# Expert tiles read through a transposing DMA instead of TensorE transposes, one Trainium2 core

## The chip, the cores and the metric

The kernel runs on one core of one Trainium2 chip, in one launch. The metric is the device time of an execution in microseconds (us). Three executions of the kernel before took 2389.89, 2390.22 and 2393.09 us, median 2390.22.

## The reference, cut to what matters

A small vision tower: 32 images of 3 x 384 x 384 are cut into 16 x 16 patches, embedded into 256 features (576 tokens an image, 18,432 tokens in all), pass one layer of decayed attention, and then a mixture of six experts, of which each token uses two:

```python
rh = jax.nn.relu(features @ router_w1 + router_b1)
expert_logits = jax.nn.softmax(rh @ router_w2 + router_b2, axis=-1)
top_w, top_i = jax.lax.top_k(expert_logits, TOP_K)
routing_weights = jax.nn.softmax(top_w, axis=-1)
h1 = jax.nn.relu(jnp.einsum('bsd,edh->bseh', features, expert_w1) + expert_b1)
h2 = jax.nn.relu(jnp.einsum('bseh,ehf->bsef', h1, expert_w2) + expert_b2)
expert_out = jnp.einsum('bsef,efo->bseo', h2, expert_w3) + expert_b3
```

The two chosen outputs are weighted, summed and added to the token's row. All three expert matrices are 256 x 256. The change lies wholly in the stage that computes h1, h2 and expert_out.

## The kernel before, in words

**Two stages.** The first (up to about 1690 us) works on 16 pairs of images: embedding, attention, normalisation, routing. For each token it scatters one row of 264 words (`ROW`) into each of the two DRAM lists (`lists`, `expert_lists` in the profile) of the token's experts: words 0 to 127 are the 256 high halves in f16, words 128 to 255 the 256 low halves in f16 (a value is high + low), then the six gates, the token's number and a zero.

**The expert stage** runs over tiles of 512 rows (`BT`), each of one expert: 77 tiles, counted as (i, j) with j = 0 or 1 choosing one of two sets of buffers and semaphores. The helper `before_tile` gives the tile before, `tile_after` the one after. A table made at the start of the stage holds each tile's place in the lists and its expert; `entry` reads it into a register. Expert matrices lie in SBUF as high and low f16 halves, so each product is three products: high x high, high x low, low x high.

**What each engine does for a tile n, in program order** (every engine runs its own list, written out by hand; semaphores hold them together; a wait is met when the signal of the named tile has come):

- SP (`stage_b_sync`, lines 542 to 557): waits until tile n-2's transposes are done (`bt_done`) and its numbers copied (`num_ready`), then issues one DMA of 512 rows x 264 words into `rows_b[j]` (L553).
- TensorE (`stage_b_tensor`): `hidden(0, n)`, the first product, 12 matmuls of 512 columns at L598 into two banks (b_tr, b_rt in the profile); `transposes(n+1)`, 16 transposes of 128 x 128 f16 at L574 into the banks b_tok; `output(n-1)`, the third product, 24 matmuls of 256 columns at L613 into b_proj; `hidden(1, n)`, the second product, 12 matmuls at L598 into b_w and b_s.
- ScalarE (`stage_b_scalar`): `relu(0, n)`, two at L659, each as its bank is done; `copy_high(n+1)`, L650, the high half of the transposed rows from b_tok to `yt_b`; `relu(1, n)`, two; `weighted(n-1)`, four copies scaled by the gates at L668 into `og_b`, which wait until the adds of tile n-3 have landed.
- VectorE (`stage_b_vector`): `split(0, n)`, per half a cast at L760 and a subtraction at L762 that make the f16 high and low parts of h1, after which `hidden(1, n)` may start; `gates(n)`, L746 and L748, copies of gates and token numbers out of `rows_b`; `copy_low(n+1)`, L731; `out_bias(n-1)`, two at L771; `biases(n+1)`, L738; `split(1, n)`, the same two pairs for h2, which `output(n)` needs.
- POOL (`stage_b_pool`): four indirect DMAs (L826) that add 128 rows of `og_b` to `out_rows`; when the expert changes, it first waits until all the adds of the tile before have landed.

`yt_b`, the transposed rows, has one buffer; `rows_b` has two. The last tile, (38, 0), has no tile after it, so it runs without transposes and without the two copies. Tile 0's transposes stand before the loop.

Of the kernel before, what the change touches and what calls it, by code (L numbers as in the profile page):

```python
# [28 lines left out]
P = 128  # L29
# [5 lines left out]
D = 256  # L35
E = 6
# [169 lines left out]
def build(nc, x, tok_w, tok_b, decay, mix, wk, wv, wr, wo, rw1, rb1, rw2, rb2, ew1, eb1, ew2, eb2, ew3, eb3,  # L206
# [10 lines left out]
    with ctx:  # L217
# [234 lines left out]
        def halves(t):  # L452
            return t.bitcast(F16).rearrange("p (l c s) -> p l c s", l=2, c=2)
# [4 lines left out]
        mats_b = arena[:, 0:E * EW].bitcast(F16).rearrange("p (e w) -> p e w", e=E)  # L458
        rows_b = [carve(4 * ROW).rearrange("p (j w) -> p j w", j=4) for _ in range(2)]
        bias_b = [carve(EW - EW_B) for _ in range(2)]  # L460
        yt_b = halves(carve(2 * BT))
        hid = [carve(2 * BT).rearrange("p (f s) -> p f s", f=2) for _ in range(2)]
# [4 lines left out]
        gs_b = [carve(4) for _ in range(4)]  # L467
        bt_bank = b_tok
        hid_bank = [[b_tr, b_rt], [b_w, b_s]]
# [3 lines left out]
        last_tile = ((btiles - 1) // 2, (btiles - 1) % 2)  # L473
        rows_in = [sig(f"rows_in{j}", 1, 16) for j in range(2)]
        packs_in = sem("packages_in")
        bias_ready = [sig(f"bias_ready{j}", 1) for j in range(2)]
        num_ready = [sig(f"num_ready{j}", 1) for j in range(2)]
        bt_done = [sig(f"bt_done{j}", 1) for j in range(2)]
        yth_ready = [sig(f"yth_ready{j}", 1) for j in range(2)]
        ytl_ready = [sig(f"ytl_ready{j}", 1) for j in range(2)]  # L480
        hid_done = [[sig(f"hid{m}_done{j}", 2) for j in range(2)] for m in range(2)]
# [55 lines left out]
        def stage_b_sync(sp):  # L537

            sp.wait_ge(table_ready, 3)
            sp.wait_ge(dump_out, 32)  # L540
            for e in range(E):
                at = sp.value_load(tails[0:1, e:e + 1], min_val=0, max_val=dummy)
                sp.dma_start(lists[bass.ds(at, BT)], lists[dummy:dummy + BT]).then_inc(tails_out, 16)
            sp.wait_ge(tails_out, 16 * E)
            wait(sp, scat, pairs - 1)

            def body(i, half, e):
                for j in tiles_of(i):
                    at = entry(sp, 0, i, j)

                    wait(sp, bt_done[j], i - 1)
                    wait(sp, num_ready[j], i - 1)
                    sp.dma_start(rows_b[j], lists[bass.ds(at, BT)].rearrange("(j p) w -> p j w", p=P)).then_inc(  # L553
                        rows_in[j].sem, 16)

            tile_loop(sp, body)
            for j in range(2):
                wait(sp, adds_out[j], last_of(j))

        def stage_b_tensor(pe):  # L560
            mm = nc.tensor.matmul

            def transposes(i, j):

                wait(pe, rows_in[j], i)
                a, b = before_tile(i, j)
                wait(pe, yth_ready[b], a)
                wait(pe, ytl_ready[b], a)
                for l in range(2):
                    dst = bt_bank[l][:].bitcast(F16)  # L570
                    for c in range(2):
                        for t in range(4):
                            src = rows_b[j][:, t, l * P:(l + 1) * P].bitcast(F16)[:, c * P:(c + 1) * P]
                            last = nc.tensor.transpose(dst[:, c * BT + t * P:c * BT + (t + 1) * P], src, id16[:])  # L574
                last.then_inc(bt_done[j].sem, 1)

# [5 lines left out]
            def hidden(m, i, j, e):  # L582

                a, b = before_tile(i, j)
                if m == 0:
                    wait(pe, yth_ready[j], i)
                    wait(pe, ytl_ready[j], i)
                    src = yt_b
                else:
                    wait(pe, hidh_ready[0][j], i)  # L590
                    wait(pe, hidl_ready[0][j], i)
                    src = hid_b[0]
                for f in range(2):
                    wait(pe, hid_ready[m][b], a, f)
                    parts = [(matrix(e, m, lw, c, f * P, P), src[:, lx, c, :]) for c in range(2)
                             for lx, lw in ((0, 0), (0, 1), (1, 0))]
                    for n, (l, r) in enumerate(parts):
                        last = mm(hid_bank[m][f][:], l, r, start=(n == 0), stop=(n == 5))  # L598
                    last.then_inc(hid_done[m][j].sem, 1)
# [16 lines left out]
            def body(i, half, known):  # L616
# [3 lines left out]
                for j in tiles_of(i):  # L620
# [3 lines left out]
                    coming = entry(pe, 1, *after) if after else None  # L624
                    if after:
                        transposes(*after)
                    if exists(a):
# [10 lines left out]
            pe.wait_ge(packs_in, 16 * E)  # L638
            transposes(0, 0)
            tile_loop(pe, body)  # L640
            output(*last_tile, entry(pe, 1, *last_tile))

        def stage_b_scalar(act):
            f_ = nc.scalar.activation

            def copy_high(i, j):
                wait(act, bt_done[j], i)
                a, b = before_tile(i, j)
                wait(act, hid_done[0][b], a)
                f_(yt_b[:, 0], bt_bank[0][:].bitcast(F16).rearrange("p (c s) -> p c s", c=2),  # L650
                   ACT.Copy).then_inc(yth_ready[j].sem, 1)

# [19 lines left out]
            def body(i, half, e):  # L672
                for j in tiles_of(i):
                    a, b = before_tile(i, j)
                    relu(0, i, j)
                    if tile_after(i, j):
                        copy_high(*tile_after(i, j))
                    relu(1, i, j)
# [3 lines left out]
            wait(act, wkv_done, pairs - 1)  # L682
            copy_high(0, 0)
            tile_loop(act, body)
            weighted(*last_tile, last_tile[0] % 2)

        def stage_b_vector(dve):
# [38 lines left out]

            def copy_low(i, j):
                wait(dve, bt_done[j], i)
                a, b = before_tile(i, j)
                wait(dve, hid_done[0][b], a)  # L730
                v.tensor_copy(yt_b[:, 1], bt_bank[1][:].bitcast(F16).rearrange("p (c s) -> p c s", c=2)).then_inc(  # L731
                    ytl_ready[j].sem, 1)

            def biases(i, j, e):
# [6 lines left out]
            def gates(i, j, half, e):  # L741

                wait(dve, rows_in[j], i)
                wait(dve, adds_out[j], i - 2)
                n = slot(half, j)
                v.tensor_copy(gs_b[n], rows_b[j][:, :, bass.ds(e + D, 1)].rearrange("p j o -> p (j o)")).then_inc(  # L746
                    gs_ready[j].sem, 1)
                v.tensor_copy(num_b[n].bitcast(U32), rows_b[j][:, :, D + E].bitcast(U32)).then_inc(  # L748
                    num_ready[j].sem, 1)
# [25 lines left out]
            def body(i, half, e):  # L775
                this = entry(dve, 1, i, 0) if e is None else e
                for j in tiles_of(i):
# [3 lines left out]
                    after = tile_after(i, j)  # L781
                    if after:
                        copy_low(*after)
                    if exists(a):
# [12 lines left out]
            biases(0, 0, first)  # L797
            copy_low(0, 0)
            tile_loop(dve, body)
# [994 lines left out]
```

## Time and profile before

| quantity | value |
|---|---|
| median of three executions | 2390.22 us |
| profiled execution, its own time | 2394.99 us |
| its span | 2393.1 us |
| PE busy | 2134.2 us, 89% |
| PEld (weight loads) busy | 1668.3 us, 70% |
| DVE busy | 1698.4 us, 71% |
| ACT busy | 1158.8 us, 48% |
| POOL busy | 1440.9 us, 60% |
| first transposes of the expert stage | at 1692.16 us |

PE is TensorE's matmuls, PEld its weight loads, DVE is VectorE, ACT is ScalarE, POOL is GpSimd, SP the engine that only issues DMAs here. Busy shares are means over the whole span, over both stages; the expert stage is some 700 us of it. In a timeline a row is a run of instructions of one line: start, busy time (the modelled end of a matmul reaches beyond the start of the next one, so the step from start to start is the cost), and in brackets the idle time of the engine before it with what ended it. DMA shares are those of the core's 16 DMA engines.

### The profile page before, as it was taken

The numbers are of one execution on the slowest core, as the hardware profiler recorded it, in microseconds if no ns is written. First come the engines' busy times: TensorE is split into PE (matmuls) and PEld (weight loads), VectorE is DVE, ScalarE is ACT, GpSimd is POOL, SyncE is SP. The second block draws the span as 40 slices with busy tenths as digits, with TensorE's granted clock in tenths as the row PEclk, the third lists the DMA queues.
The fourth block names the chain that finished last, engine by engine and source line by source line (L and its number), as shares of the span: only waits on it lengthen the run. The fifth ranks groups of instructions, "written<-read, shape, count | busy, mean of one in ns | idle before, by whom it ended". The sixth has DMA issues, their size and how long they took to land. (4 is left out here: it accounts for less than half of the span.)

```text
span 2393.1 us, 49523 instructions
## 1 busy us (share of the span) xinstructions
PE 2134.2 (89%) x13792; PEld 1668.3 (70%) x13793; DVE 1698.4 (71%) x4108; ACT 1158.8 (48%) x2367; POOL 1440.9 (60%) x1412
## 2 busy tenths in 40 slices
PE   1699999999999899999999989873699999999996
PEld 1588887887888778878878878651466666666664
DVE  5257877777777768768778777663487777777775
ACT  2235355354453453544544635521366666666664
POOL 0225657557557476575575565742377777777776
PEclk9799999999999999999999989985899999999998
DMA  8844535436336344353373351311477667676665
GB/s 250 202 79 96 141 77 139 115 72 170 102 77 173 85 98 125 77 154 105 73 178 99 79 142 52 138 55 37 137 125 124 121 117 123 123 124 123 124 118 81
DMA packets 207344, 276.90 MB, mean 116 GB/s; under 512 B 17857, under 2 KB 195778, under 8 KB 207042
## 3 DMA queue, kind: packets, MB, share of 16 engines
q1 hardware_dynamic: 149058, 196.49, 32.3%
q0 software_dynamic: 58176, 79.34, 18.6%
q14 instruction: 89, 0.73, 0.1%
q8 instruction: 21, 0.34, 0.1%
HBM read 170.61 MB, written 108.39 MB: 117 GB/s over the span
## 5 line engine op out<-in xcount | busy, mean ns | idle before, releaser
L981 PE MATMUL b_tok<-embed_w,arena 96*128 96x256 f32 (+1 forms) x2304 | 579.6, 410 | 60.3 <-DMA arena<-in_x 51.9
L826 POOL DMA_INDIRECT out_rows<-kv,arena x308 | 500.3, 1624 | 201.7 <-ACT kv L668 104.1
L981 PEld LDWEIGHTS b_tok<-embed_w,arena 96*128 96x128 f32 (+1 forms) x2304 | 539.1, 308 | 77.4 <-issue 54.4
L1718 POOL DMA_INDIRECT expert_lists<-row,posu x288 | 296.0, 1028 | 150.5 <-issue 93.4
L1401 DVE RECIPROCAL gate<-gate 128x288 f32<-128x288 f32 x128 | 246.6, 1937 | 0.5
L1077 PE MATMUL b_w<-dec,kv 128*128 128x288 f32 (+9 forms) x1024 | 242.4, 371 | 1.4 <-DVE gate L1407 1.4
L1684 POOL TENSOR_TENSOR rwl<-gate,rwh 128x288 f16<-128x288 f32 x128 | 97.7, 768 | 222.3 <-ACT rwh L1233 221.9
L1077 PEld LDWEIGHTS b_w<-dec,kv 128*128 128x128 f32 (+1 forms) x1024 | 174.9, 191 | 69.5 <-issue 44.3
L760 DVE CAST k<-arena 128x512 f16<-128x512 f32 x308 | 135.3, 439 | 123.5 <-ACT arena L659 116.6
L762 DVE TENSOR_TENSOR k<-arena,k 128x512 f16<-128x512 f32 x308 | 213.4, 693 | 10.6
L613 PE MATMUL b_proj<-arena,k 128*128 x1848 | 215.9, 274 | 2.3 <-DVE k L760 2.3
L1323 DVE SCALAR_TENSOR_TENSOR xf<-diff,mixs,y1t 128x384 f32<-128x384 f32 x288 | 203.4, 756 | 18.8 <-POOL diff L1665 15.5
L613 PEld LDWEIGHTS b_proj<-arena,k 128*128 128x128 f16 x1848 | 178.2, 98 | 22.9 <-issue 2.8
L1678 POOL TENSOR_TENSOR xl<-xf,xh 128x768 f16<-128x768 f32 x96 | 160.7, 1680 | 48.9 <-ACT xh L1212 48.2
L1165 ACT ACTIVATE y<-h,nm,rs 128x256 f32 (+1 forms) x144 | 80.6, 592 | 181.7 <-POOL nm L1695 175.2
L659 ACT ACTIVATE arena<-b_w,arena,un 128x512 f32<-128x512 f32 x77 | 59.9, 777 | 218.8 <-issue 187.5
L998 PE MATMUL b_proj<-wh,xh 128*128 128x256 f16 x576 | 159.1, 276 | 1.1
L998 PE MATMUL b_proj<-wl,xh 128*128 128x256 f16 x576 | 159.0, 276 | 0.0
L998 PE MATMUL b_proj<-wh,xl 128*128 128x256 f16 x576 | 158.9, 276 | 0.0
L1212 ACT ACTIVATE xh<-xf 128x768 f16<-128x768 f32 x144 | 120.6, 838 | 70.4 <-DVE xf L1323 57.3
L1301 DVE BATCH_NORM_STATS2 st<-h 128x6 f32 (+1 forms) x144 | 57.5, 419 | 133.0 <-ACT h L1158 114.8
L1415 DVE SCALAR_TENSOR_TENSOR h<-b_proj,un,h 128x256 f32 (+1 forms) x144 | 63.7, 467 | 114.2 <-PE b_proj L998 58.4
(246 smaller groups left out, 4501.1 us busy)
## 6 DMA issues: line engine op xcount, KB each, us to landing
arena<-in_x SPq DMA_DIRECT2D x96, 576.0 KB, 7.8
arena<-in_x SPq DMA_DIRECT2D x96, 564.0 KB, 14.1
arena<-expert_lists SPq DMA_DIRECT2D x77, 528.0 KB, 4.5
out_rows<-h SPq DMA_DIRECT2D x144, 128.0 KB, 7.5
arena<-expert_packages SPq DMA_DIRECT2D x6, 898.0 KB, 9.0
out_rows<-kv,arena POOLq DMA_INDIRECT x308
arena<-in_ew SPq DMA_DIRECT2D x18, 256.0 KB, 5.9
expert_lists<-row,posu POOLq DMA_INDIRECT x288, 5.0
```

The lines of the kernel that those rows point to most:

```text
L613: last = mm(dst, l, r, start=(n == 0), stop=(n == 5))
L760: v.tensor_copy(hid_b[m][:, 0, f, :], hid[m][:, f, :]).then_inc(hidh_ready[m][j].sem, 1)
L762: v.tensor_tensor(hid_b[m][:, 1, f, :], hid[m][:, f, :], hid_b[m][:, 0, f, :], ALU.subtract).then_inc(hidl_ready[m][j].sem, 1)
L826: nc.gpsimd.indirect_dma_start(out, bass.IndirectOffsetOnAxis(ap=num_b[slot(half, j)][:, t:t + 1].bitcast(U32), axis=0), og_b[j][:, t, :], ...
L981: last = mm(bank_[:, 0:D], arena[0:rows, a:a + (P - 1) * PATCH + 1:PATCH], embed_w[0:rows, j, :], start=(j == 0), stop=(j == QS - 1))
L998: last = mm(dst, l, r, start=(i == 0), stop=(i == len(parts) - 1))
L1077: last = mm(b_w[:, lo:HALF], kv[p0:p0 + size, t, fs], dec[p0:p0 + size, s0:s0 + HALF - lo], start=(i == 0), stop=(i == top))
L1212: f(xh[:, i, :, group_slot(n)], xf[:, m % 2], ACT.Copy).then_inc(xh_ready.sem, 1)
L1323: last = v.scalar_tensor_tensor(out_of(g, xf[:, n % 2, c, :]), out_of(g, diff[:, c, :]), mixs[:, i, c:c + 1], at(g, c, 0), ALU.mult, ALU.add)
L1401: v.reciprocal(dst, dst).then_inc(inv_ready.sem, 1)
L1678: g_.tensor_tensor(xl[:, i, :, group_slot(n)], xf[:, (3 * n + i) % 2], xh[:, i, :, group_slot(n)], ALU.subtract).then_inc(xl_pool.sem, 1)
L1718: g_.indirect_dma_start(lists, bass.IndirectOffsetOnAxis(ap=posu[:, i, n:n + 1], axis=0), row[:, n, :], None).then_inc(scat.sem, 16)
```

## The change

Rows arrive already transposed. SP issues, per tile, one transposing DMA of the first 256 words of each of the 512 rows (512 f16 values, 1,024 bytes) straight into `yt_b[j]`, laid out as 128 partitions x 4 column groups (high and low, two halves each) x 512 rows, and one plain DMA of the last 8 words of each row (32 bytes) into a new buffer `tail_b[j]`. `yt_b` has two buffers now. The transposing DMA waits for `hid_done[0][j]` of tile n-2 (its first product is done with the buffer), the DMA of the tails, behind it on SP, for `num_ready[j]` of tile n-2. The function `transposes`, the copies `copy_high` and `copy_low` and their three pairs of semaphores are gone; `hidden(0, n)` waits for `rows_in`, `gates` for `tails_in`.

```diff
-        rows_b = [carve(4 * ROW).rearrange("p (j w) -> p j w", j=4) for _ in range(2)]
+        yt_b = [halves(carve(2 * BT)) for _ in range(2)]
+        tail_b = [carve(4 * (ROW - D)).rearrange("p (j w) -> p j w", j=4) for _ in range(2)]
         bias_b = [carve(EW - EW_B) for _ in range(2)]
-        yt_b = halves(carve(2 * BT))
...
@@ stage_b_sync
-                    wait(sp, bt_done[j], i - 1)
+                    wait(sp, hid_done[0][j], i - 1)
+                    sp.dma_start_transpose(yt_b[j].rearrange("p l c s -> p (l c) s"),
+                                           lists[bass.ds(at, BT)].bitcast(F16)[:, 0:2 * D]).then_inc(
+                        rows_in[j].sem, 16)
                     wait(sp, num_ready[j], i - 1)
-                    sp.dma_start(rows_b[j], lists[bass.ds(at, BT)].rearrange("(j p) w -> p j w", p=P)).then_inc(
-                        rows_in[j].sem, 16)
+                    sp.dma_start(tail_b[j], lists[bass.ds(at, BT), D:ROW].rearrange("(j p) w -> p j w", p=P)).then_inc(
+                        tails_in[j].sem, 16)
@@ stage_b_tensor
-            def transposes(i, j):
-
-                wait(pe, rows_in[j], i)
-                a, b = before_tile(i, j)
-                wait(pe, yth_ready[b], a)
-                wait(pe, ytl_ready[b], a)
-                for l in range(2):
-                    dst = bt_bank[l][:].bitcast(F16)
-                    for c in range(2):
-                        for t in range(4):
-                            src = rows_b[j][:, t, l * P:(l + 1) * P].bitcast(F16)[:, c * P:(c + 1) * P]
-                            last = nc.tensor.transpose(dst[:, c * BT + t * P:c * BT + (t + 1) * P], src, id16[:])
-                last.then_inc(bt_done[j].sem, 1)
...
                 if m == 0:
-                    wait(pe, yth_ready[j], i)
-                    wait(pe, ytl_ready[j], i)
-                    src = yt_b
+                    wait(pe, rows_in[j], i)
+                    src = yt_b[j]
...
-                    if after:
-                        transposes(*after)
@@ stage_b_scalar
-            def copy_high(i, j):
-                wait(act, bt_done[j], i)
-                a, b = before_tile(i, j)
-                wait(act, hid_done[0][b], a)
-                f_(yt_b[:, 0], bt_bank[0][:].bitcast(F16).rearrange("p (c s) -> p c s", c=2),
-                   ACT.Copy).then_inc(yth_ready[j].sem, 1)
...
-                    if tile_after(i, j):
-                        copy_high(*tile_after(i, j))
@@ stage_b_vector
-            def copy_low(i, j):
-                wait(dve, bt_done[j], i)
-                a, b = before_tile(i, j)
-                wait(dve, hid_done[0][b], a)
-                v.tensor_copy(yt_b[:, 1], bt_bank[1][:].bitcast(F16).rearrange("p (c s) -> p c s", c=2)).then_inc(
-                    ytl_ready[j].sem, 1)
...
-                wait(dve, rows_in[j], i)
+                wait(dve, tails_in[j], i)
                 wait(dve, adds_out[j], i - 2)
                 n = slot(half, j)
-                v.tensor_copy(gs_b[n], rows_b[j][:, :, bass.ds(e + D, 1)].rearrange("p j o -> p (j o)")).then_inc(
+                v.tensor_copy(gs_b[n], tail_b[j][:, :, bass.ds(e, 1)].rearrange("p j o -> p (j o)")).then_inc(
                     gs_ready[j].sem, 1)
-                v.tensor_copy(num_b[n].bitcast(U32), rows_b[j][:, :, D + E].bitcast(U32)).then_inc(
+                v.tensor_copy(num_b[n].bitcast(U32), tail_b[j][:, :, E].bitcast(U32)).then_inc(
                     num_ready[j].sem, 1)
...
-                    if after:
-                        copy_low(*after)
```

## Rows read from the trace of the kernel before

**Rows 1.** Windows of 100 us: engine (x) busy us each, PEclk, DMA share, GB/s

```profile
1800.00:1900.00 100.00, 99.87 (x733) 63.68 (x732) 77.70 (x159) 63.08 (x107) 73.61 (x46) 1.00 0.70 125
```

**Rows 2.** Timeline, one steady tile: start us, us, engine, line, op, tiles

```profile
1806.94 1.46 PE L598 MATMUL b_w<-k,arena 128*128 128x512 f16 x6
...
1809.53 1.46 PE L598 MATMUL b_tr<-arena 128*128 128x512 f16 x6
1809.73 0.78 ACT L659 ACTIVATE arena<-b_s,arena,un 128x512 f32<-128x512 f32 x1 [0.47 <-PE b_s L598]
...
1810.41 1.70 ACT L668 ACTIVATE kv<-arena 128x256 f32<-128x256 f32 x4
...
1812.00 0.77 ACT L659 ACTIVATE arena<-b_tr,arena,un 128x512 f32<-128x512 f32 x1
1812.12 1.06 PE L574 MATMUL b_tok<-id,arena 128*128 128x128 f16 x16
...
1813.01 2.78 PE L613 MATMUL b_proj<-arena,k 128*128 x24
...
1813.33 1.01 ACT L650 ACTIVATE arena<-b_tok 128x1024 f16<-128x1024 f16 x1
...
1814.33 0.69 DVE L762 TENSOR_TENSOR k<-arena,k 128x512 f16<-128x512 f32 x1
...
1815.08 0.68 DVE L731 COPY arena<-b_tok 128x1024 f16<-128x1024 f16 x1
...
1815.63 1.46 PE L598 MATMUL b_w<-k,arena 128*128 128x512 f16 x6
```

**Rows 3.** Timeline, the last tile, which no transposes follow

```profile
2356.88 1.46 PE L598 MATMUL b_w<-k,arena 128*128 128x512 f16 x6
...
2359.47 1.46 PE L598 MATMUL b_tr<-arena 128*128 128x512 f16 x6
...
2362.06 2.78 PE L613 MATMUL b_proj<-arena,k 128*128 x24
...
2364.26 0.69 DVE L762 TENSOR_TENSOR k<-arena,k 128x512 f16<-128x512 f32 x1
...
2365.16 1.47 PE L598 MATMUL b_w<-k,arena 128*128 128x512 f16 x6 [0.32 <-issue]
```

**Rows 4.** Timeline of POOL: catching up (first and last of 20), then steady

```profile
1755.46 1.63 POOL L826 DMA_INDIRECT out_rows<-kv,arena  x1 [3.13 <-issue]
...
1792.09 1.67 POOL L826 DMA_INDIRECT out_rows<-kv,arena  x1 [0.30 <-issue]
...
1811.70 1.61 POOL L826 DMA_INDIRECT out_rows<-kv,arena  x1 [1.29 <-ACT kv L668]
```

**Rows 5.** DMA queues and issues from 1750 to 2350 us

```profile
q0 software_dynamic: 39772, 36.21, 49.2%
q1 hardware_dynamic: 36020, 36.89, 20.3%
...
arena<-expert_lists SPq DMA_DIRECT2D x69, 528.0 KB, 4.6
```

**Rows 6.** DMA in 24 to 24.5, then 25.5 to 26 us

```profile
DMA packets 182, 0.18 MB, mean 350 GB/s; under 512 B 11, under 2 KB 182, under 8 KB 182
...
q1 hardware_dynamic: 182, 0.18, 111.1%
...
DMA packets 257, 0.18 MB, mean 369 GB/s; under 512 B 153, under 2 KB 243, under 8 KB 257
...
q1 hardware_dynamic: 257, 0.18, 126.9%
```

**Rows 7.** One tile, 1806.6 to 1815.3 us: DMA busy tenths in 40 slices

```profile
DMA  0009689999999999994098399500000009799920
```

**Rows 8.** Timeline, start of the expert stage

```profile
1692.16 1.87 PE L574 MATMUL b_tok<-id,arena 128*128 128x128 f16 x16 [34.41 <-DMA arena<-expert_lists]
...
1695.30 2.74 PE L598 MATMUL b_tr<-arena 128*128 128x512 f16 x6 [1.26 <-ACT arena L650]
```

More of the change, by code:

```diff
@@ L467, in build @@
         gs_b = [carve(4) for _ in range(4)]
-        bt_bank = b_tok
         hid_bank = [[b_tr, b_rt], [b_w, b_s]]
@@ L474, in build @@
         rows_in = [sig(f"rows_in{j}", 1, 16) for j in range(2)]
+        tails_in = [sig(f"tails_in{j}", 1, 16) for j in range(2)]
         packs_in = sem("packages_in")
@@ L477, in build @@
         num_ready = [sig(f"num_ready{j}", 1) for j in range(2)]
-        bt_done = [sig(f"bt_done{j}", 1) for j in range(2)]
-        yth_ready = [sig(f"yth_ready{j}", 1) for j in range(2)]
-        ytl_ready = [sig(f"ytl_ready{j}", 1) for j in range(2)]
         hid_done = [[sig(f"hid{m}_done{j}", 2) for j in range(2)] for m in range(2)]
@@ L638, in stage_b_tensor @@
             pe.wait_ge(packs_in, 16 * E)
-            transposes(0, 0)
             tile_loop(pe, body)
@@ L682, in stage_b_scalar @@
             wait(act, wkv_done, pairs - 1)
-            copy_high(0, 0)
             tile_loop(act, body)
@@ L797, in stage_b_vector @@
             biases(0, 0, first)
-            copy_low(0, 0)
             tile_loop(dve, body)
```

## The prediction

> **What bounds the kernel now.** I read the busy shares first, then the stage that the change touches by windows, then one tile of it by the timeline. In the expert stage TensorE is busy for 99.87 of 100 us at a granted clock of 1.00, its 2.4 GHz level, while VectorE, ScalarE and POOL have 22 to 37 us to spare and the DMA engines stand at 0.70 [rows 1]. So TensorE sets the pace, and the timeline tells by what: from one start of the second product to the next, 1806.94 to 1815.63, a tile takes 8.69 us [rows 2]. In it the second product takes 2.59 (to 1809.53), the first product 2.59 (to 1812.12), the transposes 0.89 (to 1813.01), the third product 2.62 (to 1815.63). These fill the 8.69. No other stage is touched.
>
> **What the change removes.** 16 transposes per tile, a step of 0.89 us on the engine that sets the pace. TensorE's own work falls to 8.69 - 0.89 = 7.80 us a tile. Off the path go ScalarE's copy of 1.01 us and VectorE's of 0.68 [rows 2]; both engines waited anyway.
>
> **What is late next.** The reader should follow the loop that runs beside TensorE. Let X be the moment the second product of tile n-1 ends, 1809.53. ScalarE does the relu of its second half at X+0.20, the four weighted copies from X+0.88, the relu of the first product at X+2.47; VectorE then splits, and its last subtraction ends at 1814.33 + 0.69 = X+5.49 [rows 2]. Only then may the second product of tile n start. Today it starts at X+6.10, since the transposes stand in between: 0.61 of cover. Nothing in this loop is among the removed copies (the high copy comes behind the relus, the low copy behind the split), so its length stays. With the transposes gone TensorE would be ready at X+5.21, before the loop is.
>
> The trace shows this very case once: the last tile has no transposes and no copies. There the third product starts at 2362.06, right where the first product ends; the subtraction ends at 2364.95, 5.48 behind X = 2359.47; the second product starts at 2365.16, X+5.69 [rows 3]. From 2356.88 to 2365.16 are 8.28 us. So a tile falls from 8.69 to 8.28, by 0.41 and not by 0.89. The bounds of the gain are these two; I take the lower one, because the row is the changed order itself. 76 tiles lose transposes inside the loop: 76 x 0.41 = 31.2 us.
>
> **POOL** comes next. Catching up after an expert change it did 19 steps in 1792.09 - 1755.46 = 36.63 us, 1.93 each, 7.71 for a tile's four adds; in the steady tile it waits for ScalarE (idle 1.29 before the first add) [rows 4]. 7.71 lies below 8.28, so it costs nothing, but of the 0.98 us by which it caught up per tile 0.57 are left; after each of the five expert changes (some 3.1 us of idle) it needs some five tiles instead of three. Its lag is covered by the two buffers of `og_b`.
>
> **What it adds: the DMAs.** SP issues two DMAs in place of one per tile and is otherwise idle. Per tile today the adds take 49.2% x 8.69 = 4.28 us of every DMA engine, the row loads 20.3% x 8.69 = 1.76 us; a load lands 4.6 us after its issue [rows 5]. The transposing DMA isn't in this trace. Lower bound, by bytes: 512 of 528 KB, 1.71 us. It must break each row of 1,024 bytes into four column groups of 256, so up to 2,048 pieces in place of 512. The nearest rows for small pieces: two half-microseconds with the same 0.18 MB, in which 182 packets show 111.1% of the 16 engines and 257 packets 126.9% [rows 6]. 75 more packets cost 15.8% x 0.5 x 16 = 1.26 us, 17 ns each. That gives 1.71 + 1,536 x 0.017 / 16 = 3.34, and for the 512 pieces of 32 bytes of the tails 512 x 0.017 / 16 = 0.54: 3.9 us. Upper bound: each of the 2,048 pieces costs what a whole row costs now, 4 x 1.76 + 0.54 = 7.6 us. I take 3.9, because rows 6 differ in just the thing that changes, the number of packets. With the adds that is 8.2 us in a tile of 8.28. It fits, barely. Today the engines stand still in 12 of 40 slices of a tile and are full in 20 [rows 7], so there is room, but not much.
>
> The time to land has more cover: issued when the first product of tile n-2 ends, it must be there when that of tile n starts, 2 x 8.28 - 2.59 = 14.0 us later; 4.6 us scaled by 3.9 / 1.76 is 10.2. Behind the new wait on SP stands only the tail's DMA, needed by VectorE's copies of gates; were it late, `out_bias`, `biases` and the split of h2 behind it would be late too, but it has more than a period. Today's load goes out only after VectorE's copies of gates, behind the split; the transposing DMA waits for TensorE alone and goes out about 3 us earlier in the tile, so the moved wait costs nothing.
>
> The Trainium skill speaks against the change here: VectorE: DVE Perf Modes, section "The three transpose paths", gives 1309 ns for a 128 x 128 block by DMA and 390 ns by TensorE. By that figure 16 blocks one after the other would take 20.9 us a tile, an estimate from that page, and the sum would become a loss. No row here shows such a block. The same notes' DMA: Bandwidth & Descriptors, section "Latency and other measured facts", gives 261 GB/s for one transposing kernel, an estimate of 2.0 us for 512 KB, and the sum above would stand.
>
> **Start and end.** The first product starts 3.14 us after the first transposes, 1692.16 to 1695.30 [rows 8]; that gap goes, a later landing of the first transposing DMA takes its place. Bounds: 3.1 us gained to some 4 lost; I take 0. The end (the last adds) follows the last tile unchanged.
>
> **Sum.** The profiled execution took 2395.0 us: 2395.0 - 31.2 = 2363.8. It stands 4.8 above the median of the three; the same step on the median gives 2390.2 - 31.2 = **2359.0**.
>
> **The rivals.**
> - A. The whole 0.89 is gained: 2390.2 - 76 x 0.89 = 2322.6. For it: TensorE is full. Against: the last tile and the loop's 5.49. Chance 0.04.
> - B. The DMA engines become the bound, **slower**. Place: the 16 engines, shared by the adds and the transposing DMA. It decides from 8.69 - 4.28 = 4.4 us of engine time for rows and tails on, only 0.5 above my 3.9. At the upper bound a tile is 4.28 + 7.6 = 11.9 us, 3.2 more than now: 2390 + 76 x 3.2 = 2633. Half way, at 5.75, a tile is 10.0 and the time 2490. For it: engines full in half the slices, and a transfer whose pieces must meet in one block may wait for the slowest engine, which is busy with adds. Against: small packets cost 17 ns in rows 6. Chance 0.28.
> - C. The transposing DMA works one column group after the other, each costing a landing as of today's load: 4 x 4.6 = 18.4 us a tile, slower by 76 x 9.7 = 738, so 3128. For it no row speaks; against it, that a load's 528 KB land in 4.6 all together. The Trainium skill's VectorE: DVE Perf Modes, by the figure above, would be this rival, with 76 x (20.9 - 8.69) = 928 us, 3318, as an estimate from its figure. Chance 0.08.
> - D. Between: DMA waits eat the gain, a tile takes 8.63 to 8.75, no change: 2390. Chance 0.08.
>
> **The numbers.** My forecast has 0.52 and covers tiles of 8.1 to 8.6 us, 2345 to 2385. Faster (by over 0.2%, 4.8 us, about what a measurement of this kernel can tell from no change) is the forecast and A, 0.56; within it D, 0.08; slower B and C, 0.36. The forecast's own range, with the start's bounds, is 2335 to 2385. The range leaves out A (0.04), C (0.08) and the top of B (0.07), so it runs from 2335 to 2560.
>
> **What would show it.** Right: starts of the second product 8.28 apart; TensorE with an idle of some 0.5 us before it that ends on VectorE's subtraction; ScalarE's and VectorE's chain as before; POOL's idle before a tile's first add down from 1.29 to some 0.9; the DMA share up from 0.70 to over 0.85; the landing of the transposing DMA below 14 us. Wrong: TensorE idle ahead of the first product (b_tr) with the DMA as releaser, spaced by the landing (B, C); adds that land late, seen as ScalarE's weighted copies waiting for the DMA; a loop shorter than 5.69 (A). In B the DMA share would be near 1.0; in C it would be low and the time long all the same.

## The result, and the profile after

The changed kernel took 2372.5 us, median of four executions (2369.0 to 2375.5), against 2390.6 us before; the ratio is 0.992, with an interval of 0.9906 to 0.9933. So it is faster by 0.8%, about 18 us, in the direction and range that were forecast, with some 60% of the forecast gain. The profiled execution spans 2367.3 us. Where the 31 us of the forecast went, and why only 18 arrived, is the subject of what follows.

One stretch of the expert stage by windows (columns as in [rows 1]):

```profile
1800.00:1900.00 100.00, 95.28 (x576) 56.01 (x575) 74.25 (x156) 53.48 (x97) 81.89 (x48) 1.00 0.86 126
```

TensorE is no longer full: 95.28 us of 100, still at a granted clock of 1.00, its 2.4 GHz level. The DMA engines are at 0.86 (0.70 before).

The timeline of one steady tile, the partner of [rows 2] (start, us, engine, line, operation, tiles; in brackets the idle time ahead and what ended it):

```profile
1804.76 1.47 PE L583 MATMUL b_w<-k,arena 128*128 128x512 f16 x6 [0.32 <-issue]
...
1807.36 1.46 PE L583 MATMUL b_tr<-arena 128*128 128x512 f16 x6
1807.56 0.78 ACT L634 ACTIVATE arena<-b_s,arena,un 128x512 f32<-128x512 f32 x1 [0.47 <-PE b_s L583]
...
1808.23 1.69 ACT L643 ACTIVATE kv<-arena 128x256 f32<-128x256 f32 x4
...
1808.89 0.69 DVE L727 TENSOR_TENSOR k<-arena,k 128x512 f16<-128x512 f32 x1
1808.94 2.19 POOL L788 DMA_INDIRECT out_rows<-kv,arena  x1 [0.30 <-ACT kv L643]
...
1809.83 0.76 ACT L634 ACTIVATE arena<-b_tr,arena,un 128x512 f32<-128x512 f32 x1
1809.95 2.78 PE L598 MATMUL b_proj<-arena,k 128*128 x24
...
1811.09 0.69 DVE L727 TENSOR_TENSOR k<-arena,k 128x512 f16<-128x512 f32 x1
1811.44 1.77 POOL L788 DMA_INDIRECT out_rows<-kv,arena  x1 [0.30 <-issue]
...
1812.15 0.69 DVE L727 TENSOR_TENSOR k<-arena,k 128x512 f16<-128x512 f32 x1
...
1813.05 1.47 PE L583 MATMUL b_w<-k,arena 128*128 128x512 f16 x6 [0.32 <-issue]
...
1813.52 1.55 POOL L788 DMA_INDIRECT out_rows<-kv,arena  x1 [0.31 <-issue]
...
1815.38 1.55 POOL L788 DMA_INDIRECT out_rows<-kv,arena  x1 [0.30 <-issue]
...
1815.87 0.69 DVE L727 TENSOR_TENSOR k<-arena,k 128x512 f16<-128x512 f32 x1
...
1817.23 2.19 POOL L788 DMA_INDIRECT out_rows<-kv,arena  x1 [0.30 <-ACT kv L643]
```

The second product starts at 1804.76 and 1813.05: 8.29 us, forecast 8.28. With X = 1807.36 the last subtraction ends at 1812.15 + 0.69 = X+5.48 and the second product starts at X+5.69, both to the hundredth as in [rows 3], and the third product starts with no gap behind the first. The reader should then look at POOL, the four rows L788 that start at 1811.44, 1813.52, 1815.38 and 1817.23. The first comes 3.2 us behind the start of its tile's weighted copies (1808.23), not 1.3 as in [rows 2, 4], and POOL's idle ahead of every add is only 0.30. Its four adds take all of the 8.29.

What ScalarE and SP waited for from 1700 us to the end (us in total, times, longest):

```profile
ACT kv L643 <- DMA out_rows<-kv,arena: 11.0, 9, 3.5
```

```profile
SPq L549 <- PE b_rt L583: 282.6, 73, 5.4
SPq L553 <- DVE arena L713: 41.3, 63, 2.4
```

ScalarE's weighted copies (L643) now wait for adds to land, nine times; before, never. The queues of the DMA engines from 1750 to 2350 us, the partner of [rows 5]:

```profile
q0 software_dynamic: 41047, 37.38, 49.4%
q1 hardware_dynamic: 177317, 36.77, 35.3%
```

And the start of the stage, the partner of [rows 8]:

```profile
1679.79 2.06 SPq L549 DMA_TRANSPOSE arena<-expert_lists  x1
...
1684.05 2.74 PE L583 MATMUL b_tr<-arena 128*128 128x512 f16 x6 [34.59 <-DMA arena<-expert_lists]
```

To compare executions I take the expert stage by three parts: from SP's issue of the first tile's load to the first start of the second product; the 76 steps from there to its last start; and from there to the end of the span.

| | before | after |
|---|---|---|
| issue of the first load | 1688.21 | 1679.79 |
| to the first start of the second product | 13.9 | 10.7 |
| 76 steps, sum | 663.1 | 647.1 |
| the median step | 8.69 | 8.29 |
| sum beyond 76 median steps | 2.7 | 17.1 |
| from the last start to the end | 27.9 | 29.7 |
| **stage: first issue to end** | **704.9** | **687.5** |

The stage gains 17.4 us: 76 x 0.40 = 30.4 and 3.2 at the start are gained, 14.4 are lost in steps longer than the median and 1.8 at the end. So a part of the 18 us comes from the start, which the forecast put at nothing. The other 8.4 us between the two spans lie ahead of the first issue, in the stage that the change doesn't touch, and vary from execution to execution. From here on executions are compared by the stage.

The long steps stand behind expert changes. This is the first of them in the trace of the changed kernel: POOL's adds, ScalarE's weighted copies, and the second product.

```profile
1740.35 1.55 POOL L788 DMA_INDIRECT out_rows<-kv,arena  x1 [0.30 <-issue]
...
1746.28 1.75 POOL L788 DMA_INDIRECT out_rows<-kv,arena  x1 [4.37 <-issue]
...
1750.85 1.47 PE L583 MATMUL b_w<-k,arena 128*128 128x512 f16 x6 [0.32 <-issue]
...
1754.24 1.58 POOL L788 DMA_INDIRECT out_rows<-kv,arena  x1 [0.30 <-issue]
...
1756.12 1.55 POOL L788 DMA_INDIRECT out_rows<-kv,arena  x1 [0.30 <-issue]
1756.22 1.70 ACT L643 ACTIVATE kv<-arena 128x256 f32<-128x256 f32 x4 [1.80 <-DMA out_rows<-kv,arena]
...
1761.26 2.08 PE L583 MATMUL b_w<-k,arena 128*128 128x512 f16 x6 [2.44 <-DVE k L725]
```

POOL stands still for 4.37 us until all adds of the old expert have landed (3.13 before, [rows 4]). Two tiles on, ScalarE is held for 1.80 us in front of its copies, because a buffer of `og_b` is still being read; relu 0 and the split stand behind the copies, and the second product starts 10.41 us after the one before (1750.85 to 1761.26). The forecast's sentence that the two buffers cover POOL's lag is wrong. Two questions: why is POOL so late, and is it the buffers, the DMA traffic or POOL itself that costs the 14 us?

### The profile page after: what moved, and what is told of

It reads as the page before. It is cut to its first block and busy times, and to the rows that moved or that the text cites. A ratio compares the mean times of both kernels' runs of the same rounds, so it can differ in the third digit from the quotient of the medians.

```text
span 2367.3 us, 46681 instructions
## 1 busy us (share of the span) xinstructions
PE 2068.3 (87%) x12560; PEld 1590.7 (67%) x12561; DVE 1666.1 (70%) x4031; ACT 1087.6 (46%) x2290; POOL 1471.9 (62%) x1412
## 5 line engine op out<-in xcount | busy, mean ns | idle before, releaser
L788 POOL DMA_INDIRECT out_rows<-kv,arena x308 | 532.7, 1729 | 152.0 <-issue 104.6
L943 PE MATMUL b_tok<-embed_w,arena 96*128 96x256 f32 (+1 forms) x2304 | 568.5, 404 | 59.9 <-DMA arena<-in_x 52.2
L943 PEld LDWEIGHTS b_tok<-embed_w,arena 96*128 96x128 f32 (+1 forms) x2304 | 532.6, 307 | 71.8 <-issue 53.9
L727 DVE TENSOR_TENSOR k<-arena,k 128x512 f16<-128x512 f32 x308 | 213.4, 693 | 10.6
L583 PE MATMUL b_tr<-arena 128*128 128x512 f16 x462 | 113.6, 382 | 37.8 <-DMA arena<-expert_lists 34.6
```

Source lines behind the costliest of these rows:

```text
L727: v.tensor_tensor(hid_b[m][:, 1, f, :], hid[m][:, f, :], hid_b[m][:, 0, f, :], ALU.subtract).then_inc(hidl_ready[m][j].sem, 1)
L788: nc.gpsimd.indirect_dma_start(out, bass.IndirectOffsetOnAxis(ap=num_b[slot(half, j)][:, t:t + 1].bitcast(U32), axis=0), og_b[j][:, t, :], ...
L943: last = mm(bank_[:, 0:D], arena[0:rows, a:a + (P - 1) * PATCH + 1:PATCH], embed_w[0:rows, j, :], start=(j == 0), stop=(j == QS - 1))
```

## The experiments

All stand on the changed kernel unless said otherwise. The loop over tiles was unrolled for four more bodies (one more round of four) ahead of the loop where the edit needed it (e1, e4, e5, p2, p5, c1, c2); that leaves a steady tile as it is.

| run | median, us | ratio, 95% interval | median step | 76 steps | stage | mean add |
|---|---|---|---|---|---|---|
| before | 2390.6 | | 8.69 | 663.1 | 704.9 | 1.62 |
| after | 2372.5 | 0.9920 (0.9906 to 0.9933) | 8.29 | 647.1 | 687.5 | 1.73 |
| e1, four buffers | 2370.6 | 0.9918 (0.9898 to 0.9939) | 8.29 | 635.4 | 684.2 | 1.72 |
| e3, plain load | 2370.0 | 0.9913 (0.9890 to 0.9937) | 8.29 | 644.0 | 686.2 | 1.73 |
| e4, copies moved | 2351.7 | 0.9833 (0.9806 to 0.9861) | 7.80 | 618.7 | 663.6 | 1.65 |
| e5, e4 with e1 | 2352.4 | 0.9840 (0.9817 to 0.9863) | 7.80 | 617.5 | 666.8 | 1.64 |
| p1, one SBUF input | 2359.0 | 0.9865 (0.9846 to 0.9884) | 8.29 | 634.9 | 673.6 | 1.57 |
| p2, hidden rows in PSUM | 2348.3 | 0.9815 (0.9794 to 0.9836) | 7.93 | 617.6 | 660.6 | 1.55 |
| p3, copies put back | 2371.9 | 0.9917 (0.9898 to 0.9937) | 8.29 | 645.0 | 687.7 | 1.74 |
| p4, small pieces | 2375.1 | 0.9933 (0.9913 to 0.9952) | 8.29 | 646.8 | 688.0 | 1.73 |
| p5, e4 on e3 | 2346.4 | 0.9809 (0.9779 to 0.9840) | 7.80 | 614.2 | 660.8 | 1.64 |
| c1, before with e4's edit | 2391.9 | 0.9998 (0.9985 to 1.0010) | 8.69 | 660.2 | 704.2 | 1.59 |
| c2, before with e1's edit | 2394.9 | 1.0015 (1.0001 to 1.0028) | 8.69 | 662.8 | 706.8 | 1.62 |

The ratio is to the kernel before on the same chip; steps, stage and the mean duration of POOL's adds are from the profiled execution. e1, e4, e5, c1 and c2 compute everything. e3 and p1 to p5 load the rows by a plain DMA in place of the transposing one, so they leave the transposition out; p1 also leaves out the true low halves of h1 and h2.

**e1: is it the two buffers?**

```diff
-        og_b = [... kv_flat ... for i in range(2)]
+        og_b = [... for t in (kv_flat, gate_flat) for i in range(2)]
-                wait(act, adds_out[j], i - 1)
+                landed(act, off - 2, j)
```

(`landed` waits on the semaphore of the tile's own buffer, of which there are four now; POOL waits on three of them at an expert change.)

> The changed kernel with four buffers og_b (and a semaphore each) for the weighted rows instead of two; ScalarE's weighted copies then wait for the adds of tile n-4, not n-2. Theory 1: the steady tile of 8.29 us is as predicted, and what is missing of the gain is lost after the expert changes, where POOL falls behind and ScalarE's copies wait for adds to land (11.0 us in 9 waits). Then those waits vanish, the 76 steps of the second product shrink from 647 to some 634 us, and the time from 2372 to about 2359. Theory 2 (rival): the loss comes from the transposing DMA landing late or from DMA traffic slowing TensorE's loop itself. Then four buffers change nothing: 2372.

Measured: the 76 steps fell to 635.4, as expected, and ScalarE's wait for adds is gone. But from the last second product to the end it now takes 38.2 us, not 29.7. The stage gained 3.3 us of the 13, and the median, 2370.6, can't be told from the changed kernel's. So the buffers were where TensorE's delay came from, but TensorE doesn't set the end: POOL does. With more buffers TensorE runs ahead and POOL finishes where it did. POOL's lag behind the weighted copies, 1.3 us in steady tiles before, settles at 7.1 or 9.0 here and stays there until the next expert change, though its pace in [rows 4] should make up 0.57 a tile. Theory 1 names a true wait and the wrong cause.

**e3: is it the traffic of the transposing DMA?**

```diff
-                    sp.dma_start_transpose(yt_b[j].rearrange("p l c s -> p (l c) s"), ...)
+                    sp.dma_start(yt_b[j].rearrange("p l c s -> p (l c) s"),
+                                 lists[bass.ds(at, BT)].bitcast(F16)[:, 0:2 * D].rearrange(
+                                     "(j p) w -> p j w", p=P)).then_inc(rows_in[j].sem, 16)
```

> The changed kernel with a plain DMA of the same 512 x 1024 bytes into the same buffers in place of the transposing one; the transposition is left out of the computation. Contention theory: the 2,048 small pieces of the transposing DMA slow the landing of the adds (idle at an expert change 4.4 us, 3.1 before), so with the plain DMA the idle returns to about 3.1 to 3.3, ScalarE's waits for the adds mostly vanish, the DMA share falls from 0.86 to 0.72, and the time is some 10 us lower, 2362. Rival: the shorter tile alone makes the two buffers too few; then the waits stay and the time stays at 2370 to 2374.

Measured: the share of the loads in the engines from 1750 to 2330 us fell from 36.5% to 27.5% (the rows are under p4), and POOL's idle at the five expert changes from 4.37, 4.09, 3.60, 4.29, 4.23 us to 3.10, 4.67, 3.31, 3.31, 3.30. The 76 steps are 3.1 us shorter, but the stage only 1.3, and the median 2370.0 is not told from 2372.5. The contention theory foresaw 10 us. With the plain load POOL waits 0.3 to 1.3 us less at four changes and 0.6 more at one; the traffic isn't the 14 us. As the plain load leaves the rest as it was, it also serves as the base of p1 to p5.

**What holds POOL.** The steady tile above has the answer. An undisturbed add takes 1.55 us. The one at 1817.23 takes 2.19, and its partner a tile earlier starts at 1808.94, 0.05 us into a subtraction of VectorE (L727, 1808.89 to 1809.58): 0.64 of the subtraction were left, and 1.55 + 0.64 = 2.19. The one at 1811.44 starts 0.35 into another (1811.09 to 1811.78): 0.34 left, 1.77 us, 0.22 longer than undisturbed. The subtraction has two inputs in SBUF. Over the stage the adds that start with 0.30 to 0.38 left take 1.76 to 1.79 us, those with 0.64 or 0.65 left 2.07 to 2.23. In the stretch from 1760 to 2330 us the adds of 2.0 us or more number 68 of 270 in the changed kernel and 4 of 263 before. If such an add is held until the subtraction is over, POOL can fall into step: a lag of 3.2 or 5.3 us puts one or two adds of every tile onto a subtraction, four adds then last exactly a tile, and the lag stays. The Trainium skill, Advanced Engine Details and Errata, section "GPSIMD Details", says that POOL shares a read and a write interface with VectorE and conflicts with its instructions in a 2-port performance mode or with two SBUF inputs; by the second condition the trace agrees (1.77 and 2.19 us against 1.55).

**p1: take the conflict away.** A constant bank of PSUM, free since the transposes left, stands in for one of the two SBUF inputs.

```diff
-                    v.tensor_tensor(hid_b[m][:, 1, f, :], hid[m][:, f, :], hid_b[m][:, 0, f, :],
+                    v.tensor_tensor(hid_b[m][:, 1, f, :], b_tok[0][:], hid_b[m][:, 0, f, :],
                                     ALU.subtract).then_inc(hidl_ready[m][j].sem, 1)
```

> On the plain-load variant (e3): the first input of VectorE's four subtractions per tile comes from a PSUM bank of zeros instead of SBUF; this leaves the true low half out of the computation, besides the transposition. Theory 3: an add of POOL that would start while a subtraction with two SBUF inputs runs is held until it ends (adds of 2.07 and 2.19 us begin 0.05 us into such a subtraction), so POOL falls into step with the tile at a lag of 3.2 or 5.3 us behind ScalarE and does not catch up as the sum assumed. Then all adds take 1.55 to 1.6, POOL's lag returns to 1.3 between expert changes, the 76 steps shrink from 644 towards 635 us and the time from 2370 to about 2363. Rival: the longer adds come from the DMA queues or from ScalarE's copies; then 2.19 stays and so does the time.

Adds, copies and subtractions of one steady tile of p1, from its timeline (columns as above):

```profile
1808.40 1.69 ACT L643 ACTIVATE kv<-arena 128x256 f32<-128x256 f32 x4
...
1809.00 0.69 DVE L727 TENSOR_TENSOR k<-b_tok,k 128x512 f16<-128x512 f32 x1
1809.69 1.61 POOL L789 DMA_INDIRECT out_rows<-kv,arena  x1 [1.04 <-ACT kv L643]
...
1811.26 0.69 DVE L727 TENSOR_TENSOR k<-b_tok,k 128x512 f16<-128x512 f32 x1
1811.61 1.56 POOL L789 DMA_INDIRECT out_rows<-kv,arena  x1 [0.30 <-issue]
...
1812.32 0.69 DVE L727 TENSOR_TENSOR k<-b_tok,k 128x512 f16<-128x512 f32 x1
...
1813.47 1.55 POOL L789 DMA_INDIRECT out_rows<-kv,arena  x1 [0.30 <-issue]
...
1815.33 1.55 POOL L789 DMA_INDIRECT out_rows<-kv,arena  x1 [0.30 <-issue]
...
1816.04 0.69 DVE L727 TENSOR_TENSOR k<-b_tok,k 128x512 f16<-128x512 f32 x1
```

The same kernel also shows the phase that costs 2.19 us in the changed kernel, and another one:

```profile
1858.81 0.69 DVE L727 TENSOR_TENSOR k<-b_tok,k 128x512 f16<-128x512 f32 x1
1858.86 1.55 POOL L789 DMA_INDIRECT out_rows<-kv,arena  x1 [0.30 <-ACT kv L643]
...
1860.61 0.43 DVE L725 CAST k<-arena 128x512 f16<-128x512 f32 x1 [1.11 <-ACT arena L634]
1860.72 1.75 POOL L789 DMA_INDIRECT out_rows<-kv,arena  x1 [0.31 <-issue]
```

The add at 1858.86 starts 0.05 us into a subtraction, with 0.64 left, and takes 1.55. Of the 90 adds of the stage that start inside a subtraction none takes over 1.61; in e3 there are 145, up to 2.23. The add at 1860.72 starts inside a cast of VectorE, which reads and writes SBUF, with 0.32 left, and takes 1.75. So such casts hold an add too, but only five adds of this stage start with 0.24 us or more of a cast left (1.67 to 1.75), and p1 leaves the casts as they are.

The subtractions still take 0.69 us, and the tile is still 8.29; of the steady tile only POOL has changed. Its adds in the tile above last 1.55 to 1.61 (none of the stage is above 1.75), its first add follows the copies by 1.3 (1808.40 to 1809.69), and it is idle for 1.04 in front of it. After the second expert change the lag goes 3.3, 2.5, 1.8, 1.3 and after the later ones about the same: three tiles. The stage is 673.6 us, 31.3 less than before, and the median 2359.0, 11 us below e3. Theory 3 holds; its numbers were on the cautious side. That 2359.0 is to the tenth the time forecast for the whole change is chance: p1's 31.3 us are 28.2 of steps, 3.2 at the start and 0.1 lost at the end, the forecast's 31.2 were steps alone, and p1 doesn't transpose.

**p3: did the removed copies count?**

```diff
                     relu(0, i, j)
+                    if tile_after(i, j):
+                        f_(dummy_b[j], b_tok[0][:, 0:D]..., ACT.Copy)
...
                     after = tile_after(i, j)
+                    if after:
+                        v.tensor_copy(dummy_b[2 + j], b_tok[1][:, 0:D]...)
```

> On the plain-load variant: the two removed copies put back as dummies of the same size out of PSUM (ScalarE 1.0 us behind relu 0, VectorE 0.68 behind the gates). If, as predicted, the copies lay beside the path, the steady tile stays 8.29 and the time 2368 to 2374. Rival: part of the gain came from the copies; then the tile goes up towards 8.4 to 8.7.

Measured: a step of 8.29 and 2371.9 us, 1.9 above e3 with intervals that nearly coincide. The copies were beside the path, as the prediction priced them.

**p4: what do small pieces cost?**

```diff
-                    sp.dma_start(yt_b[j]..., lists[bass.ds(at, BT)]...)
+                    rows = lists[bass.ds(at, BT)].bitcast(F16)[:, 0:2 * D].rearrange("(t p) w -> t p w", p=P)
+                    for t in range(4):
+                        sp.dma_start(yt_b[j].rearrange("p l c s -> p (l c) s")[:, :, t * P:(t + 1) * P],
+                                     rows[t].rearrange("p (g w) -> p g w", g=4)).then_inc(rows_in[j].sem, 16)
```

> The plain-load variant with each row written as four pieces of 256 bytes (2,048 pieces a tile, in four DMAs of 128 rows; the transposition is left out). Piece theory: the transposing DMA costs what its pieces cost; then the loads' share of the engines rises from 27.5% to about the 35% of the changed kernel, adds land later at an expert change (3.3 to 4.2), and the time is that of the changed kernel, 2372. Rival: the crossbar costs something of its own; then this share stays below 31%, and the plain variant's 2370 stays. By rows 6 of before (17 ns for a piece) 1,536 more pieces are 1.6 us of engine time, 20% of a tile, so up to 47%: that would say that the estimate in the prediction was right for plain pieces.

The queue of the loads from 1750 to 2330 us in e3 and in p4 (packets, MB, share of the engines):

```profile
q1 hardware_dynamic: 72814, 37.26, 27.5%
```

```profile
q1 hardware_dynamic: 179520, 36.79, 33.4%
```

107,000 more packets take 33.4 - 27.5 = 5.9% of 16 x 580 us, 548 us: 5.1 ns each. The prediction's 17 ns, out of [rows 6], was three times too much. The changed kernel over the same stretch:

```profile
q1 hardware_dynamic: 177317, 36.77, 36.5%
```

That is as many packets as p4's, within 2%, and 3.1 points more. Of the 9.0 points between e3 and the changed kernel the small pieces make 5.9, so the piece theory stands for the larger part. The other 3.1 points, 3.1% x 580 us / 68 tiles = 0.26 us a tile, are at most what the transposing itself costs. The times of p4, the changed kernel and e3 aren't told apart.

**e4, e5, p2, p5: what sets the 8.29?** If it is the row of relu 1, weighted copies, relu 0 and split, taking the copies out of the row must shorten the tile.

```diff
                     relu(0, i, j)
+                    if exists(i - 1):
+                        weighted(i - 1, j, 1 - half)
                     relu(1, i, j)
-                    if exists(a):
-                        weighted(a, b, half if j else 1 - half)
```

> The changed kernel with ScalarE's weighted copies of tile n-2 put between relu 0 and relu 1 of tile n (before: those of tile n-1 behind relu 1). Loop theory: the 8.29 us come from relu 1, weighted copies, relu 0 and the split in a row; taking the copies out of the row lets a steady tile fall to 7.8 us (TensorE) or 7.7 (POOL), and with the expert changes, which POOL can then no longer make up, 77 x 7.71 + 5 x 4.1 = 614 us for the stage instead of 647: about 2340. Rival: something else (the DMA traffic at 0.86, or the semaphore round between engines) sets 8.29; then the tile stays at 8.29 and the time at 2372.

> Both edits together: copies of tile n-2 between the relus, and four buffers. Loop theory with POOL as the next bound: POOL is then busy or in a change's wait all the time, so the four buffers add little: 2335 to 2340. If instead the two buffers are what costs time in the moved version, this one is 10 us or more below it.

Measured: the steady tile is 7.80 in both, TensorE's own work as the prediction summed it, and e4 takes 2351.7 us, a ratio of 0.983. The loop theory holds. The total fell short of 2340 by 12, and here is why (waits of e4 from 1720 to 2330 us):

```profile
ACT kv L646 <- DMA out_rows<-kv,arena: 61.5, 37, 5.9
...
DVE arena L714 <- DMA out_rows<-kv,arena: 20.3, 15, 4.8
```

ScalarE waits 61.5 us for adds, and the copies of gates on VectorE 20.3: POOL, at 1.65 us an add and a tile of 7.8, is the bound now, and some steps grow to 13.8 us. More buffers don't help (e5 2352.4). ScalarE's waits for adds are gone there, but VectorE's copies of gates, which need the adds of tile n-4 landed, wait for them 28.0 us (same stretch), and steps still grow to 12.7:

```profile
DVE arena L735 <- DMA out_rows<-gate,arena: 16.0, 6, 4.7
...
DVE arena L735 <- DMA out_rows<-kv,arena: 12.0, 5, 4.7
```

> On the plain-load variant (the transposition is left out of the computation, the rest is whole): copies of tile n-2 between the relus, as in e4, and the hidden rows kept in the two PSUM banks that the transposes left free, so that casts and subtractions read PSUM and the subtractions have one SBUF input. Theory 3 with TensorE as the bound: tile 7.80, POOL at 1.55 to 1.6 an add, 7.45 a tile, so it makes up 0.35 a tile; 5 to 10 us below e4's 2351: 2343. Against: a cast out of PSUM takes some 0.65 in place of 0.43, which lengthens relu, split and second product by up to 0.5; if that is more than the slack, a tile is 7.9 to 8.1 and the time 2350 to 2365.

p2 has e4's order on the plain load and keeps the hidden rows in the two freed banks. There is one set of them for h1 and h2, so a relu of one now waits for the split of the other:

```diff
-                    wait(act, hidl_ready[m][b], a, f)
+                    if m:
+                        wait(act, hidl_ready[0][j], i, f)
+                    else:
+                        wait(act, hidl_ready[1][b], a, f)
-                    f_(hid[m][:, f, :], hid_bank[m][f][:], ACT.Relu, ...)
+                    f_(b_tok[f][:], hid_bank[m][f][:], ACT.Relu, ...)
-                    v.tensor_copy(hid_b[m][:, 0, f, :], hid[m][:, f, :])
+                    v.tensor_copy(hid_b[m][:, 0, f, :], b_tok[f][:])
...
-                    v.tensor_tensor(hid_b[m][:, 1, f, :], hid[m][:, f, :], ...)
+                    v.tensor_tensor(hid_b[m][:, 1, f, :], b_tok[f][:], ...)
```

Its adds are at 1.55, the mean of the stage, and none is above 1.62, so with the casts out of SBUF too nothing holds POOL; its lag shrinks by some 0.5 us a tile after an expert change, back to 1.3. But the tile is 7.93. The casts take 0.68 us out of PSUM against 0.43, and the relus have the new wait; which of the two makes the 0.13 isn't separated. 2348.3 us, where 2343 was expected.

> The plain-load variant with the copies of tile n-2 between the relus and the hidden rows in SBUF: the partner of p2 (2348.3, a tile of 7.93 with casts out of PSUM). Theory 3: with two SBUF inputs POOL takes 7.7 to 8 a tile and ScalarE waits for adds as in e4, a tile of 7.80 in between, and the time is some 3 us above p2, 2351. If the held adds cost nothing in this order, it is below p2 by 76 x 0.13 = 10 us, 2338.

p5 took 2346.4, 2 us below its partner p2, with intervals that overlap by most of their width. My expectation of 3 above was a miss: the two prices (a held POOL in p5, the longer tile in p2) come out about equal. So in this order p2's edit wins nothing.

**c1 and c2: the same edits on the kernel before.**

> The kernel before (with TensorE's transposes) with the edit of e4: weighted copies of tile n-2 between the relus. It should do nothing here: TensorE fills the tile of 8.69 us and the loop through ScalarE has 0.61 to spare, so a tile stays 8.69 and the time within 3 us of 2390. Rival: the loop already costs before; then the tile falls below 8.69.

> The kernel before with the four buffers of e1. ScalarE's copies never wait for adds in its trace, and POOL's lag behind them is back at 1.3 us a few tiles after each expert change, so nothing changes: a tile of 8.69, within 3 us of 2390. Rival: the buffers help by themselves, by 5 us or more.

Ratios 0.9998 and 1.0015: c1 is no change, and c2 is barely above one, by some 3.6 us (interval 1.0001 to 1.0028), a little more than the 3 expected; where they are, I didn't settle. The edit of e4 that is worth 20 us on the changed kernel is worth nothing on the one before. TensorE filled its tile, as the prediction read it.

## Why the prediction was right, and where it was wrong

- **TensorE sets the pace before.** Right: c1 changes nothing and c2 gains nothing, and the tile stays at 8.69 in both.
- **The gain is 0.41 a tile, not 0.89, since relu, copies, relu and split are late next.** Right: 8.29 against 8.28, X+5.48 and X+5.69 as read from the last tile. e4 shows the loop to be the cause, p3, on the plain load, that the copies were beside it. 76 steps give 30.4 us; forecast 31.2. Rival A falls. The mean step with its losses, 8.51, lies in the forecast's 8.1 to 8.6 and below rival D's 8.63 to 8.75, by little.
- **The start is worth 0.** Too low by 3.2 us, at the bound of 3.1 that was given: the first tile's rows are used 4.26 us after their issue (1679.79 to 1684.05). Before, the plain load was issued at 1688.21 and used by the transposes at 1692.16 [rows 8], 3.95 us after its issue. The plain load of e3 takes 3.93. So the transposing DMA's rows are in use 0.3 us later, and the gap of 3.14 is gone. These 3.2 us hide a part of what the next step lost: in the steps and at the end alone the stage gained 14.2.
- **POOL costs nothing.** This is the step that failed. It was priced by its pace while catching up, 7.71 a tile in [rows 4], and this pace was taken to hold at any phase against VectorE. In the changed kernel POOL is held by the subtractions at a lag of 3.2 or 5.3 us, where four adds take 8.29, and makes up nothing. Expert changes then meet a POOL that is already late; the buffers run out; steps of 9 to 10.4 us follow, 14.4 us in all, and the end comes 1.8 later. "Some five tiles" to recover became never. p1, which differs from e3 in that conflict alone, has a stage shorter by 12.6 us (686.2 to 673.6) and steps of 634.9 in place of 644.0.
- **The DMA engines have room.** Right, with a wrong size. Rows and tails took 36.5% of 580 us for 68 tiles, 3.1 us a tile, not 3.9, since a small packet costs 5 ns and not 17. The share rose from 0.70 to 0.86. Rival B had the chance of 0.28 mostly from that price; its break-even of 4.4 us wasn't near.
- **Rival C** and the figure of 1309 ns for a 128 x 128 block (the Trainium skill, VectorE: DVE Perf Modes, "The three transpose paths"): the first product, which waits for all sixteen blocks, started 4.26 us after the issue, at most 0.27 us a block. For one block by itself the page may hold; no run here shows it. The measurement decides for a transfer of sixteen.
- **What the profile would show**: TensorE idle of 0.32 ahead of the second product (0.5 foreseen), DMA share 0.86 (over 0.85). Wrong: POOL's idle ahead of a tile's first add, 0.9 foreseen and 0.30 found. And ScalarE's copies waiting for adds was named as a sign of a DMA bound; it was a sign of POOL.

What would have shown it beforehand: in the steady tile before, POOL's second add takes 1.77 and the others 1.56 to 1.61, and the 1.77 starts inside a subtraction:

```profile
1813.26 0.69 DVE L762 TENSOR_TENSOR k<-arena,k 128x512 f16<-128x512 f32 x1
...
1813.62 1.77 POOL L826 DMA_INDIRECT out_rows<-kv,arena  x1 [0.30 <-issue]
```

I didn't ask what lengthened it.

**Left open.** Doubling the transposing DMA, to find the load at which it becomes the bound, wasn't tried, nor the edits of p1, p2 and p3 beside the transposing DMA itself. The 3.1 points between p4 and the changed kernel may be the transposing or the different number of DMAs. And no run took only the casts' hold on POOL away.

## What to carry to other kernels

When the bound engine gets shorter, take the next loop from a place in the trace where the removed work happens to be missing; here the last tile gave 8.28 for 8.29. Then ask of an engine that must catch up not only how fast it is, but at which phases against its neighbour's instructions it is held, since a periodic kernel can lock it there. And see who ends the kernel: waits removed from TensorE's loop (e1) are worth little while POOL's last adds set the end. The version to keep is e4, full computation, 2351.7 us.

## What had not been expected of the hardware

- An add of POOL (indirect DMA, 1.55 us) that starts while VectorE subtracts with two SBUF inputs lasts longer by about what is left of the subtraction: 1.77 with 0.34 left, 2.07 or 2.19 with 0.64 left. With one input in PSUM those that start inside a subtraction take 1.55 to 1.61. A cast from SBUF to SBUF holds an add in the same way (1.75 with 0.32 left); with the casts out of PSUM no add of p2 takes over 1.62.
- POOL's lag behind ScalarE stays at fixed values between expert changes: 3.2 or 5.3 us in the changed kernel, 7.1 or 9.0 with four buffers (e1), 1.3 in the kernel before and in p1.
- SP needs 1.6 to 3.2 us, median 2.3, to issue one transposing DMA of 512 KB, against 0.38 for a plain one. It cost nothing here: SP then waited for TensorE for 282.6 us all the same.
- Packets of 256 bytes in place of 1,024 cost 5 ns each, and reading 512 KB through the transposing path 0.8 us of engine time a tile more than plainly (36.5% against 27.5% of 580 us for 68 tiles).
